# Two of the five moving sums of an up unit, computed by GpSimd in place of VectorE

### Which function is being tuned?

```python
def ffn(x, gate_w, up_w, down_w, gate_scale, up_scale, down_scale):   # H = 2048, I = 6144
    gate = silu((x @ fp8(gate_w)) * gate_scale)
    up   = (x @ fp8(up_w)) * up_scale
    fuse = gate * up
    return (fuse @ fp8(down_w)) * down_scale

x = x + layernorm(mixer(layernorm(x)))        # projections, conv, scan, gate, output projection
x = x + layernorm(ffn(layernorm(x)))
```

### What was edited?

GpSimd computes P2 and P7 of each up unit, VectorE keeps P5, P1 and P6. A new semaphore p_xs counts the two sums, and v_f counts 7 steps per up unit in place of 9. GpSimd waits until the four blocks that the sums read are written (v_f at 4), behind its weight load of the unit. The down unit, the next writing of fm and gq, and the load that uses the same memory wait for p_xs as well.

```diff
@@ gp: at the end of a unit's loop body, behind unit_weights(n + 3) and cast8
+                if kind == "U":
+                    g.wait_ge(v_f, 7 * BEF["U"][n] + 4)
+                    g.tensor_add(xb_block(P2, q), bk(fm, 1), xb_block(P4, q)).then_inc(p_xs, 1)
+                    g.tensor_sub(xb_block(P7, q), bk(fm, 0), xb_block(P4, q)).then_inc(p_xs, 1)
@@ sy: load of rbuf ahead of P1 and PF
                     if kind == "U":
-                        y.wait_ge(v_f, 9 * BEF["U"][n + 1])
+                        y.wait_ge(v_f, 7 * BEF["U"][n + 1])
+                        y.wait_ge(p_xs, 2 * BEF["U"][n + 1])
@@ te: first down unit of a phase
-                    fu = 9 * BEF["U"][n]
-                    when = {P4: 3, P3: 4, P5: 5, P1: 6, P6: 7, P2: 8, P7: 9}
-                    need = lambda pl: (lambda k: t.wait_ge(v_f, fu - 9) if k == 0 else
-                                       (t.wait_ge(v_f, fu - 9 + when[pl]) if k == 7 else None))
+                    fu, gu = 7 * BEF["U"][n], 2 * BEF["U"][n]
+                    when = {P4: 3, P3: 4, P5: 5, P1: 6, P6: 7}
+                    late = {P2: 1, P7: 0}
+                    need = lambda pl: (
+                        (lambda k: t.wait_ge(p_xs, gu - 2) if k == 0 else
+                         (t.wait_ge(p_xs, gu - late[pl]) if k == 7 else None)) if pl in late else
+                        (lambda k: t.wait_ge(v_f, fu - 7) if k == 0 else
+                         (t.wait_ge(v_f, fu - 7 + when[pl]) if k == 7 else None)))
@@ sc: gate unit, ahead of writing gq
-                    s.wait_ge(v_f, 9 * BEF["U"][n])
+                    s.wait_ge(v_f, 7 * BEF["U"][n])
+                    s.wait_ge(p_xs, 2 * max(BEF["U"][n] - 1, 0))
@@ ve: up unit
                     v.wait_ge(s_g, 4 * BEF["G"][n])
+                    v.wait_ge(p_xs, 2 * f)
                     v.scalar_tensor_tensor(bk(fm, 0), bank(b0), u1s, bk(gq, 2), ALU.mult, ALU.mult).then_inc(v_f, 1)
...
                     v.tensor_add(xb_block(P5, q), a11, a12).then_inc(v_f, 1)
                     v.tensor_add(xb_block(P1, q), a11, a22).then_inc(v_f, 1)
                     v.tensor_sub(xb_block(P6, q), a21, a11).then_inc(v_f, 1)
-                    v.tensor_add(xb_block(P2, q), a21, a22).then_inc(v_f, 1)
-                    v.tensor_sub(xb_block(P7, q), a12, a22).then_inc(v_f, 1)
```

More of the change, by code:

```diff
@@ L204, in build_nc @@
         p_xc, p_u1, p_ln1, v_w43, p_tr = sem("p_xc"), sem("p_u1"), sem("p_ln1"), sem("v_w43"), sem("p_tr")
+        p_xs = sem("p_xs")
         t_q1, t_in, t_dt, t_gate = sem("t_q1"), sem("t_in"), sem("t_dt"), sem("t_gate")
@@ L342, in banks_free @@
                 elif kind == "U":
-                    e.wait_ge(v_f, 9 * BEF["U"][n] + which + 1)
+                    e.wait_ge(v_f, 7 * BEF["U"][n] + which + 1)
                 else:
@@ L422, in gp @@
                     g.wait_ge(v_s, 6 * n + 1)
-                    g.wait_ge(v_f, 9 * BEF["U"][n])
+                    g.wait_ge(v_f, 7 * BEF["U"][n])
                     g.wait_ge(q_r0, 16 * (b + 1))
@@ L1294, in ve @@
                     v.scalar_tensor_tensor(xb_block(P3, q), o11[:, :], u0, bk(gq, 0), ALU.mult, ALU.mult).then_inc(v_f, 1)
-                    v.wait_ge(v_f, 9 * f + 4)
+                    v.wait_ge(v_f, 7 * f + 4)
                     a12, a21, a22, a11 = bk(fm, 0), bk(fm, 1), xb_block(P4, q), xb_block(P3, q)
```

### What does the profiler show before the change?

The page is one execution under the profiler, slowest core; times in us unless marked ns, Lnnn a source line. Parts: engine busy times, 40 slices in busy tenths (PEclk is TensorE's granted clock), DMA queues, the critical chain, the costliest instruction groups (busy, mean ns, idle before and its releaser), DMA issues.

```text
span 3691.1 us, 47438 instructions; the slowest of 8 cores (3662.9 to 3691.1 us)
## 1 busy us (share of the span) xinstructions
PE 3269.2 (89%) x14624; PEld 1442.1 (39%) x14624; DVE 2550.8 (69%) x3486; ACT 1059.9 (29%) x1171; POOL 360.2 (10%) x513
## 2 busy tenths in 40 slices
PE   6786999999987997779978989999889999999980
PEld 2232444444433443334433334444334444444430
DVE  3784787777774566657766786776578667767645
ACT  2553666666651122112112110112311111111120
POOL 0410000000000110110110002001100000110010
PEclk8898999999998999899989999999999999999995
DMA  7377998898527789665697778325544332442348
GB/s 173 90 97 105 138 119 108 101 116 99 86 87 243 244 248 261 197 205 120 135 182 203 171 154 243 131 92 182 189 152 151 147 117 91 170 184 92 109 137 188
DMA packets 172099, 559.07 MB, mean 151 GB/s; under 512 B 16896, under 2 KB 59952, under 8 KB 135760
## 3 DMA queue, kind: packets, MB, share of 16 engines
q0 software_dynamic: 43680, 282.31, 38.7%
q1 hardware_dynamic: 128176, 273.72, 23.7%
HBM read 517.17 MB, written 183.50 MB: 190 GB/s over the span
## 4 chain that ended last, share of the span: by engine, by line
PE 70%; DVE 11%; DMA 8%; issue 5%; ACT 3%; another core or an unknown queue 1%; SPq 1%; DVEq 0%; POOL 0%; ACTq 0%; POOLq 0%
PE pp L731 45%; PE pp L648 21%; DMA atb<-ats 2%; PE pp L739 2%; DMA atb<-x2s 1%; DMA out<-foh 1%; DVE u L1030 1%; PE pp L636 1%; DVE sb L1273 1%; PE pp L673 1%; DMA XA<-cxs 1%; DVE tb L1229 1%; DVE atb L1153 1%; DMA parts<-pbuf 1%
## 5 line engine op out<-in xcount | busy, mean ns | idle before, releaser
L648 PE MATMUL pp<-ln,slab 128*128 128x512 bf16 x4032 | 888.2, 381 | 26.6 <-DVE tails L1046 26.6
L648 PEld LDWEIGHTS pp<-ln,slab 128*128 128x128 bf16 x4032 | 395.8, 98 | 508.1 <-issue 37.3
L731 PE MATMUL pp<-XA,W 128*128 128x512 bf16 x1792 | 438.6, 389 | 98.8 <-DVE tb L1229 90.0
L731 PE MATMUL pp<-XA,wr 128*128 128x512 bf16 x1792 | 432.6, 385 | 28.7 <-DMA XA<-cxs 14.2
L948 ACT ACTIVATE tb<-pp 128x512 f32<-128x512 f32 x176 | 104.7, 595 | 973.0 <-PE pp L731 970.6
L1043 DVE SCALAR_TENSOR_TENSOR cbuf<-pp,chanv_s,cbuf 128x1021 f32<-128x1021 f32 (+2 forms) x192 | 246.1, 1282 | 139.6 <-ACT cbuf L895 126.2
L731 PEld LDWEIGHTS pp<-XA,W 128*128 128x128 bf16 x1792 | 174.5, 99 | 331.5 <-issue 139.5
L731 PE MATMUL pp<-XB,W 128*128 128x512 bf16 x1024 | 259.5, 399 | 42.9 <-DVE tb L1229 42.4
L731 PEld LDWEIGHTS pp<-XA,wr 128*128 128x128 bf16 x1792 | 177.1, 99 | 251.2 <-issue 48.7
L731 PE MATMUL pp<-XB,wr 128*128 128x512 bf16 x1024 | 251.3, 389 | 25.8 <-ACT pbuf L959 12.4
L1229 DVE TENSOR_TENSOR tb<-tb,pp 128x512 f32<-128x512 f32 x176 | 120.6, 685 | 214.4 <-ACT tb L948 214.3
(11 more groups left out here) (136 smaller groups left out, 3988.6 us busy)
## 6 DMA issues: line engine op xcount, KB each, us to landing
wr<-w8s POOLq DMA_DIRECT2D x144, 1024.0 KB, 5.0
parts<-pbuf SPq DMA_DIRECT2D x48, 1024.0 KB, 7.9
rbuf<-parts SPq DMA_DIRECT2D x96, 512.0 KB, 5.8
w8s<-wf POOLq DMA_DIRECT2D x72, 512.0 KB, 12.0
wr<-wo16s POOLq DMA_DIRECT2D x32, 1024.0 KB, 8.4
xs<-x SPq DMA_DIRECT2D x64, 256.0 KB, 7.5
slab<-win POOLq DMA_DIRECT2D x32, 512.0 KB, 10.3
slab<-wgt POOLq DMA_DIRECT2D x32, 512.0 KB, 13.1
```

The costliest lines, as they stand in the source:

```text
L648: last = t.matmul(pp[pj][:, s * HW:(s + 1) * HW], slab[:, col + k * 128:col + (k + 1) * 128], bk(ln1[h], 2 * k + s), start=(k == 0), stop= ...
L731: last = t.matmul(bnk, wt[:, col + k * 128:col + (k + 1) * 128], block(p, k), start=(start and k == 0), stop=(stop and k == 7), skip_group ...
```

### How fast was the old version?

| | |
|---|---|
| time, median of 3 runs | 3694.53 us (3687.81 to 4086.79) |
| the profiled execution's own time | 3692.63 us |
| its span, slowest core | 3691.1 us |
| TensorE (PE) busy | 3269.2 us, 89% |
| VectorE (DVE) busy | 2550.8 us, 69% |
| ScalarE (ACT) busy | 1059.9 us, 29% |
| GpSimd (POOL) busy | 360.2 us, 10% |
| chain that ended last | PE 70%, DVE 11%, DMA 8%, issue 5%, ACT 3% |
| TensorE idle at L731 until tb (L1229) is there | 132.4 us in 35 waits |
| one of the moving sums of an up unit on VectorE (L1297 to L1301) | 418 to 425 ns, 48 of each |
| GpSimd's 128x512 f32 sums in down and projection units (L425, L426) | 1256 and 1257 ns, 48 of each |

### Did it help?

Slower: a run takes 1.8% more time than it did.

With the change the kernel takes 1.0181 times as long as before (95% interval 1.0155 to 1.0206), which is 67 us more on the 3693.23 us of the kernel before. The median over all runs of the changed kernel, 3845.78 us, is of no use here: in half of them one die ran at a lower clock and took longer, as it does in some runs of the kernel before. The profiled execution took 3753.47 us.

What follows compares the result with a forecast made beforehand. TensorE was taken to bound the stage, with VectorE only just in time. To 3694.5 us it added 62 us for later tb in 48 up units and 5 us for lower clock: 3762 us, 3715 to 3795 in 8 cases of 10.

Steps and rivals of the forecast that it cites:

- VectorE is on the path ahead of tb: Up units: VectorE's work from first moving sum to the subtraction into tb sets the end; fifth product already 0.12 us late.
- The hold-up, taken from the first stage: Up units: VectorE gets one operation in per GpSimd operation; 2.0 us lost against 0.67 saved, 48 x 1.3 = 62 us.
- The clock: Gate units with normalization tiles: longer TensorE waits bring the lower clock more often, an estimated 5 us more.
- The total of 3762 us: Whole kernel: 3694.5 + 67 us; chance of slower by over 2% 0.39, within 2% 0.59.
- The other side: Up units: VectorE's gapless bf16 operations keep GpSimd waiting until the subtraction, nothing is lost, 3681 us; no separate chance given.
- The handover: Rival from the one-column experiment, not the prediction: waits and p_xs signals cost the time, which stays at 3740 to 3765 us.

### Why was the prediction right, and which term was too small?

**The main cause.** The kernel takes 67 us more because, while a GpSimd sum moves its data, VectorE's bf16 operations with two inputs in SBUF stand still, and VectorE is on the path to tb. Two sums of VectorE went from 419 and 418 ns to 1375 and 1370 ns, a loss of 1.91 us per up unit for two sums of about 0.34 us each that it no longer makes; tb came 1.28 us later in plain gate units, and TensorE waited for it. That makes 59 us over the 48 up units, and the lower clock behind longer waits adds 23 us; what makes 67 of these 82 us is said under the total. With GpSimd's two sums cut to one column of 512, all waits and signals kept, the two were back at 418 ns and the kernel took 0.9966 times its old time, against 1.0181 with full sums. The Trainium skill, page "SBUF — State Buffer", section "SBUF: two separate sides", says that VectorE and GpSimd share a pair of ports under an exclusive lock held for the whole instruction, and that a VectorE operation with two SBUF inputs meets it against a GpSimd one that reads SBUF. The traces agree: VectorE's sum ended 0.28 us behind GpSimd's in all 96 cases on the slowest core, and an operation with one input in PSUM was not held up (0.69 us beside a running GpSimd sum). No run here separates GpSimd's reads from its writes.

**VectorE is on the path ahead of tb: right.** The prediction read from the old trace that TensorE's fifth product started 0.12 us late already, so that any delay of tb reaches TensorE. With the change that product waited 1.20 us in the up-to-gate unit looked at, and the way from tb to tb grew from 13.70 to 14.98 us in plain gate units.

**The hold-up, taken from the first stage: right.** The prediction read there, in the old trace, that VectorE gets one operation in per GpSimd operation and ends 0.27 us behind it. The sum was 2.0 us lost less 0.67 us saved, 1.3 us per up unit; the traces show 1.28 us in plain gate units. The 62 us for 48 up units measure 59 us (54 in the 42 gate units behind an up unit and 4.6 in the six up units ahead of a down unit, where part of the delay is hidden: 0.8 us each and not 1.3).

**The clock: right in kind, too small by more than four times.** The prediction gave 5 us to the lower clock behind longer waits in the gate units that carry normalization tiles. The traces show 23 us. It had one product at the lower clock before it (3.57 us for eight matmuls in place of 1.89) and took such products to become somewhat more frequent; in fact they went from 14 of 57 to 54 of 57. Each costs more than its own 1.7 us, as part of the next product is slow too: with the change the way from tb to the next tb is 2.1 us longer where the product is slow (12.7 and 10.6 us). With GpSimd's sums only ahead of plain gate units the ratio was 1.0118 and 14 of 57 were slow. The ratios put the difference between that kernel and the full change at 0.0063 x 3693 = 23 us; the traces put it at 41 us for the 14 units left out, 18 in waits and 23 in the clock. The intervals allow 12 us on either side of the 23, so part of this gap stays unexplained.

**The total of 3762 us.** 1.0181 x 3693.2 is 3760 us. The terms as measured, 59 and 23 us, give 82, and stretches that the change doesn't touch came out about 10 us shorter in the profiled execution. So the closeness of the total is in part luck: the clock's term was 18 us too small, and the forecast counted neither the 10 us of those stretches nor the 3 us that the six up units ahead of a down unit saved.

**The other side, refuted.** The prediction's strongest way to a faster kernel was that VectorE's gapless bf16 operations would keep GpSimd waiting. They don't: GpSimd's first sum takes 1388 ns where it starts during VectorE's P5, against 1148 ns where it starts beside an operation that reads PSUM. So it is held up by some 0.24 us, less than the one VectorE operation under way (0.42 us), and goes ahead of VectorE's next. (This rival counted 15 loaded gate units behind an up unit; there are 14, as one stands behind a down unit.)

**The handover, refuted as a cause.** Waits and signals between the engines cost nothing that shows, as the kernel with GpSimd's sums cut to one column was not slower than the kernel before (0.9966).

### What carries over to other kernels?

Before work is moved from VectorE to GpSimd, look at what VectorE does while GpSimd would run: a 128x512 bf16 sum that costs VectorE 0.34 us held it up by 0.95 us from GpSimd here, so the move loses where VectorE is on the path, unless it has idle time there or works with one input in PSUM. The same two sums started behind tb, where VectorE had slack, cost nothing (ratio 1.0000), but gained nothing that was measured either: in plain gate units TensorE was nearly bound by its own pace, so that of the 0.64 us by which tb came earlier 0.45 were lost again before the next tb. And when a wait of TensorE that is near 3 us grows, price the clock too: here a slow product behind such a wait cost 2.1 us with what follows it.

### What was not expected of the hardware?

The lower clock does not simply follow the length of the wait ahead. The table counts the same 57 fifth products of gate units with normalization tiles ("loaded"), with the mean wait ahead of them. Four of its rows are variants of the change: "plain only" has GpSimd's sums only ahead of gate units without such tiles, "one column" has them cut to one column of 512, "behind tb" has them started once tb is written, and "one sum" leaves GpSimd one sum of the two.

```
                      mean wait, us (core 1)   slow of 57
before                        3.25               14
plain only                    3.29               14
one column                    2.67               30
behind tb                     2.63               30
one sum                       3.85               50
the change                    4.59               54
```

Longer waits made nearly all of them slow, but waits shorter than before also made more of them slow than before. The mean hides that in every kernel the same two of the 15 units of a core, the first two with FOUT tiles, waited 5 us or more, and the product behind was slow each time. Of the other products on cores 0 to 3, counting the incomplete ones too, 5 of 48 were slow at waits of 2.8 to 3.2 us (before), 46 of 48 at 4.1 to 4.4 us (the change), but 22 of 52 at 2.1 to 2.6 us (one column). Timeline of TensorE in the run with one column:

```profile
2097.19 1.89 PE L738 MATMUL pp<-XA,W 128*128 128x512 bf16 x8 [2.15 <-DVE tb L1241]
2123.67 1.89 PE L738 MATMUL pp<-XA,W 128*128 128x512 bf16 x8 [2.15 <-DVE tb L1241]
2150.15 3.02 PE L738 MATMUL pp<-XA,W 128*128 128x512 bf16 x8 [2.15 <-DVE tb L1241]
2178.32 1.89 PE L738 MATMUL pp<-XA,W 128*128 128x512 bf16 x8 [2.15 <-DVE tb L1241]
2204.80 3.06 PE L738 MATMUL pp<-XA,W 128*128 128x512 bf16 x8 [2.15 <-DVE tb L1241]
```

The wait is 2.15 us each time, and the product behind it takes 1.89, 3.02 or 3.06 us. This ate most of what the two kernels with an earlier tb should have gained in loaded units: with one column tb came 0.7 us earlier there, and the way behind it grew by 0.5 us in LN2 and 0.3 us in FOUT units. With the sums behind tb it was 0.6 and 0.8 us, and of the 0.8 about half is no clock: where the product was fast, the next tb came 1.0 us later than in the kernel with one column (11.5 and 10.5 us), as VectorE, held up by GpSimd, still had its tiles to do, while TensorE kept its pace. What decides between a fast and a slow product at the same wait was not tried and stays open.
